# End stage of a transformer block: attention shift carried to the end, second normalisation and final shift on ScalarE, fused last additions, turn of the sums sooner

### Which function is being tuned?

```python
def _layernorm(x, axis=-1, eps=1e-05):
    m = jnp.mean(x, axis=axis, keepdims=True)
    v = jnp.var(x, axis=axis, keepdims=True)
    return (x - m) / jnp.sqrt(v + eps)

def attention(x, w_qkv, w_o):              # x: (1, 2048, 256)
    q, k, v = ...                          # 16 heads of 128
    scores = jnp.einsum('bhqd,bhkd->bhqk', q, k) / jnp.sqrt(jnp.float32(D_HEAD))
    probs = jax.nn.softmax(scores, axis=-1)
    values = jnp.einsum('bhqk,bhkd->bhkd', probs, v)   # column sums of probs times v
    values = values.transpose(0, 2, 1, 3).reshape(b, s, N_HEADS * D_HEAD)
    return jnp.einsum('bsf,fh->bsh', values, w_o)

def ffn(x, w1, b1, w2, b2):                # w1q, w2q: ternary weights
    h = jnp.einsum('bsd,fd->bsf', x, w1q) + b1
    h = jax.nn.gelu(h, approximate=False)
    return jnp.einsum('bsf,df->bsd', h, w2q) + b2

x = x + _layernorm(attention(_layernorm(x), w_qkv, w_o))
x = x + _layernorm(ffn(_layernorm(x), w1, b1, w2, b2))
```

### What does the change do?

A normalised tensor is x·r - m·r. The first normalisation's -m·r (attention_shift) is no longer added before the second normalisation, whose result does not depend on a constant per row; it is added at the very end, together with that of the last normalisation (out_shift). VectorE multiplies by r and adds in one operation per tile (attention_add, finish_add). GpSimd makes the shifts with small products. ScalarE applies the second normalisation (input_norm), adds the final shift to all chunks but the last (shift_out) and the attention shift to the last chunk ahead of time (base_of_last); finish_tile now subtracts the mean before it waits for the inverse deviation, and multiplies and adds in one operation. The order of VectorE's work is partly new, and TensorE turns the column sums ahead of last_output(1). The declarations of the new small tensors and semaphores are cut here.

```diff
...
-            def deviations_of_chunk(c):
-                deviations(slice(2 * c, 2 * c + 2))
+            def tiles_of(c):
+                return slice(2 * c, 2 * c + 2)
+
+            def attention_deviations(c):
+                deviations(tiles_of(c))
+                pool.wait_ge(ln_rstd, sets)
+                pool.wait_ge(end_mean, sets - XB)
+                pool.tensor_tensor(attention_shift[:, tiles_of(c)], end_neg_mean[:, 0, tiles_of(c)], rstd[:, tiles_of(c)],
+                                   ALU.mult).then_inc(attention_shifted, 1)
+
+            def input_deviations(c):
+                pool.wait_ge(attention_shifted, c + 1)
+                deviations(tiles_of(c))
+                pool.wait_ge(ln_rstd, sets)
+                pool.wait_ge(end_mean, sets - XB)
+                pool.tensor_tensor(shift[:, tiles_of(c)], end_neg_mean[:, 1, tiles_of(c)], rstd[:, tiles_of(c)],
+                                   ALU.mult).then_inc(shift_ready, 1)
+
+            def finish_deviations(c):
+                pool.wait_ge(shift_ready, XB + c + 1)
+                deviations(tiles_of(c))
+                pool.wait_ge(ln_rstd, sets)
+                pool.wait_ge(end_mean, sets - XB)
+                pool.tensor_tensor(out_shift[:, tiles_of(c)], end_neg_mean[:, 2, tiles_of(c)], rstd[:, tiles_of(c)],
+                                   ALU.mult).then_inc(out_step, 1)
+                pool.wait_ge(out_step, c + 1)
+                pool.wait_ge(attention_shifted, c + 1)
+                pool.tensor_tensor(out_shift[:, tiles_of(c)], out_shift[:, tiles_of(c)], attention_shift[:, tiles_of(c)],
+                                   ALU.add).then_inc(out_shift_ready, 1)
...
             for c in range(2):
-                deviations_of_chunk(c)
-                deviations_of_chunk(c)
+                attention_deviations(c)
+                input_deviations(c)
             for c in range(CHUNKS):
                 split_hidden(c, (0, 1))
                 if c + 2 < CHUNKS:
-                    deviations_of_chunk(c + 2)
+                    attention_deviations(c + 2)
                 split_hidden(c, (2, 3))
                 if c + 2 < CHUNKS:
-                    deviations_of_chunk(c + 2)
+                    input_deviations(c + 2)
                 if c:
-                    deviations_of_chunk(c - 1)
+                    finish_deviations(c - 1)
+            pool.wait_ge(shift_ready, XB + CHUNKS)
...
-                pe.wait_ge(xn_ready, TILES + c + 1)
+                pe.wait_ge(xn_ready, TILES + 2 * c + 2)
...
             last_output(0)
-            pe.wait_ge(exp_done, exps - EXPS + 1)
-            last_output(1)
             pe.wait_ge(exp_done, exps)
             turn_columns(LAST)
+            last_output(1)
             last_output(2)
...
+            def input_norm(c):
+                act.wait_ge(shift_ready, XB + c + 1)
+                for t in range(2 * c, 2 * c + 2):
+                    act.activation(x_place(c)[:, t % 2, :], acc[:, t, :], ACT.Identity, bias=shift[:, t:t + 1],
+                                   scale=rstd[:, t:t + 1]).then_inc(xn_ready, 1)
+
+            def shift_out(c):
+                act.wait_ge(out_shift_ready, c + 1)
+                act.wait_ge(ffn_added, c + 1)
+                for t in range(2 * c, 2 * c + 2):
+                    ins = act.activation(acc[:, t, :], acc[:, t, :], ACT.Identity, bias=out_shift[:, t:t + 1], scale=1.0)
+                ins.then_inc(rows_done, 1)
+
+            def base_of_last(c):
+                act.wait_ge(attention_shifted, c + 1)
+                for t in range(2 * c, 2 * c + 2):
+                    ins = act.activation(acc[:, t, :], acc[:, t, :], ACT.Identity, bias=attention_shift[:, t:t + 1], scale=1.0)
+                ins.then_inc(last_based, 1)
+
+            input_norm(0)
             split_turned(0)
...
-                    if c == 0 and f == FT - 3:
+                    if f == (3 if c < 2 else 5) and c + 1 < CHUNKS:
+                        input_norm(c + 1)
+                    if f == 5 and c == 0:
                         split_turned(1)
+                    if f == 1 and c == CHUNKS - 1:
+                        base_of_last(c)
                 if 1 <= c < CHUNKS - 1:
                     split_turned(c + 1)
+                if c >= 2:
+                    shift_out(c - 2)
+            shift_out(CHUNKS - 2)
...
+            def end_stats(kind, c, src):
+                nonlocal sets
+                variances(sets, pair(c), src)
+                dve.tensor_scalar(end_neg_mean[:, kind, 2 * c:2 * c + 2], mv[:, 2 * c:2 * c + 2, 0], -1.0, None, ALU.mult)\
+                    .then_inc(end_mean, 1)
+                sets += 1
+
             def attention_stats(c):
-                nonlocal sets
-
                 dve.wait_ge(y_used, YS * LAST + c + 1)
                 dve.wait_ge(ln_step, ln_steps)
-                variances(sets, pair(c), lambda t: acc[:, t, :])
+                end_stats(0, c, lambda t: acc[:, t, :])
                 attention_set[c] = sets
-                sets += 1
-
-            def attention_norm(c):
-
-                nonlocal sets
-                dve.wait_ge(ln_rstd, attention_set[c] + 1)
+
+            def attention_add(c):
+
+                dve.wait_ge(ln_rstd, attention_set[c])
+                dve.wait_ge(x_again[c], 16)
                 for t in pair(c):
-                    then(spread(acc[:, t, :], acc[:, t, :], t))
-                dve.wait_ge(x_again[c], 16)
-                settled()
-                for t in pair(c):
-                    then(dve.tensor_tensor(acc[:, t, :], acc[:, t, :], x_place(c)[:, t % 2, :], ALU.add))
+                    then(dve.scalar_tensor_tensor(out=acc[:, t, :], in0=acc[:, t, :], scalar=rstd[:, t:t + 1],
+                                                  in1=x_place(c)[:, t % 2, :], op0=ALU.mult, op1=ALU.add))
                 settled()
                 dve.wait_ge(ln_step, ln_steps)
-                variances(sets, pair(c), lambda t: acc[:, t, :])
-                input_set[c] = sets
-                sets += 1
-
-            def input_norm(c):
-
-                dve.wait_ge(ln_rstd, input_set[c] + 1)
-                for t in pair(c):
-                    ins = spread(x_place(c)[:, t % 2, :], acc[:, t, :], t)
-                ins.then_inc(xn_ready, 1)
+                end_stats(1, c, lambda t: acc[:, t, :])
...
-                need(dve, rows_done, c - 1)
+                need(dve, ffn_added, c - 1)
                 ffn = ffn_rows(c)
                 dve.tensor_tensor(ffn, ps_f[c % 2].rearrange("p (t d) -> p t d", t=2),
                                   b2[:, :].unsqueeze(1).broadcast_to([P, 2, HID]), ALU.add).then_inc(f_used, 1)
                 dve.wait_ge(f_used, c + 1)
                 dve.wait_ge(ln_step, ln_steps)
-                variances(sets, pair(c), lambda t: ffn[:, t % 2, :])
+                end_stats(2, c, lambda t: ffn[:, t % 2, :])
                 finish_set[c] = sets
-                sets += 1
-
-            def finish_norm(c):
-                dve.wait_ge(ln_rstd, finish_set[c] + 1)
+
+            def finish_add(c):
+                dve.wait_ge(ln_rstd, finish_set[c])
                 ffn = ffn_rows(c)
                 for t in pair(c):
-                    then(spread(ffn[:, t % 2, :], ffn[:, t % 2, :], t))
-                settled()
-                tiles = slice(2 * c, 2 * c + 2)
-                dve.tensor_tensor(acc[:, tiles, :], acc[:, tiles, :], ffn, ALU.add).then_inc(rows_done, 1)
+                    ins = dve.scalar_tensor_tensor(out=acc[:, t, :], in0=ffn[:, t % 2, :], scalar=rstd[:, t:t + 1],
+                                                   in1=acc[:, t, :], op0=ALU.mult, op1=ALU.add)
+                ins.then_inc(ffn_added, 1)
 
             def finish_tile(t):
 
...
                 dve.wait_ge(ln_step, ln_steps)
                 variances(sets, [tile], lambda _: ffn)
                 sets += 1
+                then(dve.tensor_scalar(ffn, ffn, mv[:, tile, 0:1], None, ALU.subtract))
+                settled()
+                dve.wait_ge(last_based, 1)
                 dve.wait_ge(ln_rstd, sets)
-                then(normalise(ffn, ffn, tile))
-                settled()
-                dve.tensor_tensor(acc[:, tile, :], acc[:, tile, :], ffn, ALU.add).then_inc(rows_done, 1)
+                dve.scalar_tensor_tensor(out=acc[:, tile, :], in0=ffn, scalar=rstd[:, tile:tile + 1], in1=acc[:, tile, :],
+                                         op0=ALU.mult, op1=ALU.add).then_inc(tile_done, 1)
 
             last_rows(0)
             attention_stats(0)
             last_rows(1)
-            attention_norm(0)
-            input_norm(0)
+            attention_add(0)
             attention_stats(1)
+            last_rows(2)
+            last_rows(3)
             split_turned(0)
-            last_rows(2)
-            attention_norm(1)
-            last_rows(3)
-            input_norm(1)
+            attention_add(1)
             attention_stats(2)
```

(30 more changed lines are left out.)

### Where does the old version spend its time?

The page is one execution under the profiler, slowest core; times in us unless marked ns, Lnnn a source line. Parts: engine busy times, 40 slices in busy tenths (PEclk is TensorE's granted clock), DMA queues, the critical chain, the costliest instruction groups (busy, mean ns, idle before and its releaser), DMA issues.

```text
span 1289.8 us, 18861 instructions
## 1 busy us (share of the span) xinstructions
PE 1251.0 (97%) x6362; PEld 988.5 (77%) x6362; DVE 1065.7 (83%) x2261; ACT 1019.2 (79%) x1985; POOL 992.1 (77%) x625
## 2 busy tenths in 40 slices
PE   6899999999999999999999999999999999997997
PEld 5667878778787878787787878787877877786997
DVE  6887878788787878787888878787888888787896
ACT  5887888888888879888888888798888888884442
POOL 5489998788787878888887878788887868482554
PEclk9999999999999999999999999999999999998999
DMA  3473645455463546364554635453645536463000
GB/s 115 94 156 75 131 102 119 91 103 115 89 122 81 118 87 124 73 127 91 103 115 82 127 78 116 95 119 70 131 91 103 106 75 131 108 139 115 9 26 33
DMA packets 70103, 128.46 MB, mean 100 GB/s; under 512 B 34748, under 2 KB 55100, under 8 KB 57336
## 3 DMA queue, kind: packets, MB, share of 16 engines
q0 software_dynamic: 14944, 103.82, 39.2%
q1 hardware_dynamic: 55064, 23.46, 7.1%
HBM read 21.23 MB, written 6.41 MB: 21 GB/s over the span
## 4 chain that ended last, share of the span: by engine, by line
PE 73%; ACT 13%; DVE 8%; issue 4%; POOL 1%; DMA 0%; SPq 0%; POOLq 0%; ACTq 0%; DVEq 0%
PE ps_s L585 46%; PE ps_x L585 26%; DVE qmax L1204 4%; ACT probs L993 4%; ACT probs L997 3%; ACT probs L1006 3%; ACT pool_sum L1006 2%; DVE v_lo L1153 1%; DVE acc L1367 1%; ACT v_hi L935 1%; POOL rstd L421 1%; ACT c_row L1015 1%; DVE stats L1104 1%; DMA acc<-in_x 0%; POOL hid_lo L558 0%
## 5 line engine op out<-in xcount | busy, mean ns | idle before, releaser
L1204 DVE TENSOR_REDUCE qmax<-ps_s 128x1 f32<-128x512 f32 x1024 | 684.6, 686 | 147.2 <-PE ps_s L585 144.7
L993 ACT ACTIVATE probs<-ps_s,negmax 128x512 f32<-128x512 f32 x512 | 348.8, 691 | 168.3 <-DVE negmax L1208 168.3
L507 POOL TENSOR_TENSOR pool_sum<-probs,pool_sum 128x2048 f32<-128x2048 f32 x95 | 446.9, 4704 | 35.0 <-ACT probs L1006 34.8
L585 PE MATMUL ps_s<-k_hi,q_hi 128*128 128x512 f32 x1024 | 413.1, 403 | 8.1 <-ACT probs L993 5.0
L585 PE MATMUL ps_s<-k_lo,q_hi 128*128 128x512 f32 x1024 | 400.4, 391 | 0.0
L585 PE MATMUL ps_s<-k_hi,q_lo 128*128 128x512 f32 x1024 | 399.9, 391 | 0.0
L997 ACT ACTIVATE probs<-ps_s,negmax 128x1024 f32<-128x1024 f32 x256 | 288.4, 1126 | 0.0
L585 PEld LDWEIGHTS ps_s<-k_hi,q_hi 128*128 128x128 f32 x1024 | 192.2, 188 | 95.1 <-ACT probs L997 34.3
L493 POOL TENSOR_SCALAR probs<-probs,rinv 128x2048 f32<-128x2048 f32 x95 | 192.5, 2026 | 72.4 <-DVE rinv L1218 71.7
L585 PEld LDWEIGHTS ps_s<-k_hi,q_lo 128*128 128x128 f32 x1024 | 192.3, 188 | 41.8
L585 PEld LDWEIGHTS ps_s<-k_lo,q_hi 128*128 128x128 f32 x1024 | 192.7, 188 | 30.6
(11 more groups left out here) (183 smaller groups left out, 2044.5 us busy)
## 6 DMA issues: line engine op xcount, KB each, us to landing
dma_sum<-probs POOLq DMA_DIRECT2D x95, 1024.0 KB, 7.1
w_quantised<-quantised POOLq DMA_DIRECT2D x14, 256.0 KB, 2.7
ffn_raw<-in_w SPq DMA_DIRECT2D x9, 256.0 KB, 3.9
wq_raw<-in_w_qk SPq DMA_DIRECT2D x16, 128.0 KB, 2.5
wk_raw<-in_w_qk SPq DMA_DIRECT2D x16, 128.0 KB, 2.5
wv_raw<-in_w_v SPq DMA_DIRECT2D x16, 128.0 KB, 2.0
wo_raw<-in_w_o SPq DMA_DIRECT2D x16, 128.0 KB, 2.0
ffn_raw<-in_w SPq DMA_DIRECT2D x14, 128.0 KB, 3.2
```

Source lines behind the costliest of these rows:

```text
L507: pool.tensor_tensor(pool_sum[:, :], probs[:, buffer(h, u), :], pool_sum[:, :], ALU.add).then_inc(pool_added, 1)
L585: ins = pe.matmul(ps, a, b, start=first and i == 0, stop=last and i == n - 1)
L993: act.activation(probs[:, buffer(h, r), bank * BANK:(bank + 1) * BANK], score_bank(r, bank), ACT.Exp, bias=negmax[:, r % 2:r % 2 + 1], sca ...
L1204: dve.tensor_reduce(qmax[:, r % 2, bank:bank + 1], score_bank(r, bank), AX_X, ALU.max).then_inc(qmax_done, 1)
```

### How long did it take before?

| | us |
|---|---|
| median of three runs | 1290.67 (1290.53 to 1291.59) |
| profiled execution, its own time | 1291.9 |
| span of the profile | 1289.8 |

### What did the forecast say?

In the last 120 us TensorE was taken to set the pace, then VectorE's chain the end. Terms 0.8 + 1.8 + 1.5 made 4.1 us, less 0.3 for the clock and new waits: 1286.9 us, range 1284.9 to 1289.0.

### Did it help?

Run time stayed within half a per cent, down by 0.25%.

The changed kernel takes 1288.2 us (median of 14 runs, 1286.65 to 1290.14), the kernel before 1291.42 us (median of 14 runs beside them, 1290.21 to 1294.43). The ratio is 0.9975, 95% interval 0.9967 to 0.9983, so it is 3.2 us faster (2.2 to 4.3). The profiled execution of the changed kernel took 1289.81 us, with a span of 1288.0 us.

A forecast was written before the change was run, and what follows sets the result against it.

The forecast's parts named there:

- The start: From column sums to first transposes: turning sums first and one fused operation, less work given back, net about 0.65 us sooner.
- The second chunk: Up to the first down-projection: second up-projection near 1190.4 instead of 1188.7, yet first down-projection some 0.8 us sooner.
- both waits counted as gone: TensorE's waits before the first down-projection: 0.9 us for the third normalisation and 1.3 us for the sums, forecast to go.
- TensorE's clock: Second chunk: the clock may fall in the longer gap; 0.3 us taken off the sum for the clock and new waits.
- The middle: VectorE loses some 2 to 4 us of work per chunk, so TensorE's 1.8 us of waits for its subtraction should go.
- The tail: VectorE from 1277.86 to the end: separate 0.69 us addition goes, one 0.41 us operation per last two tiles hidden; 1.5 us.
- The strongest way to the other side: Seven chunks: Identity between Gelus reloads ScalarE's table, 1.28 us each, so ScalarE lags TensorE; about 1300 us; chance of slower 0.04.

### Why was the prediction right in sum, and wrong in one step?

The main cause of the gain is the work taken off VectorE in the middle of the end stage, the stretch from the first down-projection (the product with w2) to the end of the second to last chunk. Before, VectorE was busy for 66.5 of 79 us there and twice kept TensorE waiting, 0.74 and 1.05 us. With the fused operations it is busy for 37.5 us, TensorE has no gap at all, and the stretch fell from 79.61 to 77.06 us. Two runs show that it was the load: the kernel before without one operation per chunk (its last addition) came to 77.30 us in the old order, and the changed kernel with the second normalisation back on VectorE for chunks 3 to 7 stayed at 77.06 us, with VectorE busy for 47.0 us.

Forecast were 1286.9 us, within 1284.9 to 1289.0, and a gain of about 4 us over a measured 1290.67. Measured were 1288.2 us, 0.9975 (0.9967 to 0.9983) of the kernel before, which took 1291.42 us beside it. The direction and the range held, but that the sum came so close is partly luck: the errors of the terms had opposite signs, and the terms did not always follow from their own parts. By terms:

- **The start (sums turned ahead of a product, one fused operation for two, the second normalisation on ScalarE), forecast 0.65 us sooner: close, but not by its parts.** The first transposes come 9.65 us after the column sums, before 10.43, so 0.78 us sooner. In four more traces with the new start it was 9.64 or 9.65 us. The parts named, 0.6 and 0.9 us gained against 0.2 and 0.2 us given back, make 1.1 us. Measured are 0.57 us up to the copy of the turned sums (2.45 us behind the sums' end before, 1.88 now), and 0.21 us from there to the transposes instead of 0.5.
- **The second chunk, forecast as a net gain that brings the first down-projection 0.8 us sooner, the start included: wrong.** It starts at 1199.94 instead of 1198.25 us; counted from the first transposes it is 2.33 us later. (By its own numbers, 2.2 us of waits gone and 1.7 eaten, the forecast would have been 0.5 us and not 0.8.) The mechanism had been seen: VectorE now makes the third chunk's addition, which waits for GpSimd, ahead of the subtraction (the low half of the second chunk's transposed rows) that the second up-projection (the product with w1) needs. The deviation came 0.7 us sooner, as forecast, and both waits counted as gone, 0.9 and 1.3 us, are gone. What failed is the size of the new wait. The up-projection started at 1191.28, not near 1190.4, mainly because the addition took 1.94 us instead of 0.9; 1.26 us of GpSimd's own subtraction fall into it. The trace of the kernel before shows the same lengthening: its addition of x took 0.76 us for two tiles with GpSimd idle and 1.67 us for the third chunk, beside GpSimd's subtraction (1172.91 and 1189.69 us). And TensorE's clock, which was named as a risk and priced in 0.3 us together with other waits, fell to 1.2 GHz after the 3.84 us of idle time, which cost 1.5 us. With the third chunk's addition and the second chunk's subtraction swapped back, and nothing else, the first down-projection came 3.52 us sooner and the kernel took 0.9933 (0.9916 to 0.9949) of the time of before. With the gap filled by 28 matmuls that nobody needs, VectorE was late all the same, but the next 54 matmuls took 6.74 us instead of 8.23. So in these traces 2.0 us were the order and 1.5 us the clock. The size varies with the execution: over the same code the first down-projection starts 21.54, 22.25 and 22.49 us after the first transposes in three traces with the old start, and 23.65, 23.87 and 25.65 us in three with the new one, so the loss is 1.2 to 4.1 us, a loss in each pair.
- **The middle, forecast 1.8 us: right, and too small.** It was 2.55 us. The 1.8 us were the idle time alone. TensorE also starts slowly after each wait: the 48 matmuls after the wait for the sums took 5.99 us and now take 5.76, and 48 after a wait for the subtraction took 6.02 us. Three such waits make about 0.7 us, an estimate from these two, which with the 1.8 us is the 2.5.
- **The tail (the separate last addition gone, and one operation of each of the last two tiles moved into a wait), forecast 1.5 us: mechanism right, size off.** It was 0.94 us to the end of the span. Up to the second to last tile it is 0.62 us, where 0.69 was forecast, and in the last two tiles 0.48 us instead of 0.82; the way from VectorE's last operation to the end of the span is 0.16 us longer. The fused form of the last two tiles alone, put into the kernel before, saved 0.56 us for both, since the fused operation takes 0.48 us, 0.05 more than the addition it replaces, and starts later after GpSimd's result. Why the way behind it gets longer isn't shown; in that run too it took 2.35 us, before 2.16.
- **The strongest way to the other side, a table load of ScalarE at each change between Identity and Gelu: it did not happen.** The end stage of the changed kernel has one table load, of 1.28 us, as before.

The errors had opposite signs: -0.1 us in the start, +2.5 in the second chunk (2.33 us later from the first transposes on, where 0.15 us sooner was forecast), -0.75 in the middle, +0.6 in the tail. The traces thus show 1.94 us of the 4.1 us of the forecast's terms, the medians 3.2.

The Trainium skill, "TensorE: Matmul & The Clock Gate", section "Part 1: The HAM clock gate", says that the array is throttled by default and that activity releases it, with 1.2 GHz for the idle state. The traces agree: the granted clock is 0.50 after an idle time of 3.84 us, and 1.00 throughout where the same gap was filled or cut to 0.9 us.

The Trainium skill, "SBUF — State Buffer", section "Who interferes with whom", says that a VectorE instruction with two inputs in SBUF contends with a GpSimd instruction that reads SBUF. The Trainium skill, "SBUF — State Buffer", section "Summary: rules for kernel authors", adds that the one issued second is blocked until the first has finished. The traces fit: the fused addition of the changed kernel, with two inputs in SBUF, takes 0.87 us for two tiles where GpSimd is idle and 1.94 us where GpSimd's subtraction of 1.26 us, which started just ahead of the second tile, runs beside it.

What stays open: the traces have the end stage 1.94 us shorter, the medians differ by 3.2 us (2.2 to 4.3). The end of the column sums lies anywhere from 1164.41 to 1166.42 us in eight traces of the same attention code, and the stretch up to the first down-projection varies by 0.95 us in three traces of the old code and by 2.0 us in three of the new. Both are of the size of the 1.3 us in question, so these aren't attributed.

### What carries over to other kernels?

Count a wait of TensorE twice when an order of work makes it longer: the idle time itself, and what the next matmuls lose when the clock has fallen (here 3.84 us of idle time cost 1.5 us more; in another execution 3.72 us cost 2.6). When work is taken off a loaded in-order engine, go through its list of calls again for an operation that has to wait for another engine and now stands ahead of one that TensorE needs; one such line held back 3.5 us here, where the whole change brought 3.2. And if an engine is only just overloaded, as VectorE was in the middle here, a small cut of its work can give nearly all there is to get: 6 us less of 66.5 brought 2.31 of 2.55 us there, and the other 23 us brought 0.24 us more.

### What did the runs show of the hardware that was not expected?

- TensorE's clock can fall after the idle time is over. In the changed kernel's trace it fell some 1.4 us into the work: the first eleven matmuls behind the gap of 3.84 us still start about every 0.12 us, then 16 start every 0.21 us, then it is 0.12 again. In a second trace nine came ahead of the fall. In a third, with the same code up to there and a gap of 3.72 us, the granted clock was at 0.50 from 1190.5 us on, 0.8 us before the matmuls resumed; 26 then started every 0.21 us, and the 54 took 9.34 us instead of 8.23.
- ScalarE applies a scale and a shift from tiles to 128x256 float32 in 0.59 us, and the shift alone in 0.50 us; VectorE's fused operation takes 0.48 us on the same shape where GpSimd doesn't disturb it.
- One and the same attention stage ended within a range of 2.0 us in eight traces, so a difference of a microsecond between two single executions is no evidence; two stretches behind a common mark repeat far better (the middle took 77.05 or 77.06 us and the start 9.64 or 9.65 us in five traces). The stretch with the falls of the clock doesn't: over the same code it took 23.65, 23.87 and 25.65 us.
